# Sixteen experts of a gathered feed-forward block in one stage, with gathers issued between scatters

**Profiler page.** How to read it: one execution, slowest core, us unless ns; L and a number is a source line. 1 busy time by engine, 2 the same in 40 slices (tenths; PEclk the granted TensorE clock), 3 DMA queues, 4 the chain that set the end, 5 groups by cost and what they waited for, 6 DMA issues and landing times.

```text
span 4209.3 us, 47897 instructions
## 1 busy us (share of the span) xinstructions
PE 3041.7 (72%) x17768; PEld 2101.8 (50%) x17824; DVE 2008.7 (48%) x5360; ACT 1214.9 (29%) x2078; POOL 523.4 (12%) x484
## 2 busy tenths in 40 slices
PE   4254676337678887686887878688787796987868
PEld 3153454236435664462574556445664562575545
DVE  3834544662476425427553352566425427642442
ACT  1012554102242132434222332332132334222242
POOL 0043101015131100003020000031000003020000
PEclk8577888758878789897886988888798897977988
DMA  3032000014001000010100000100000010100000
GB/s 121 9 104 64 6 5 18 29 64 117 17 1 41 1 0 1 1 37 1 40 1 0 1 1 1 37 2 39 1 1 1 1 37 0 40 1 1 1 1 36
DMA packets 48572, 92.35 MB, mean 22 GB/s; under 512 B 4160, under 2 KB 36928, under 8 KB 46272
## 3 DMA queue, kind: packets, MB, share of 16 engines
q1 hardware_dynamic: 37104, 80.72, 5.4%
q0 software_dynamic: 11264, 8.92, 1.5%
HBM read 78.88 MB, written 12.32 MB: 22 GB/s over the span
## 4 chain that ended last, share of the span: by engine, by line
PE 57%; DVE 24%; ACT 8%; DMA 4%; issue 4%; POOL 1%; SPq 1%; DVEq 1%; POOLq 1%; ACTq 0%; another core or an unknown queue 0%
PE bank L366 10%; PE bank L353 9%; PE bank L311 3%; DVE arena L2182 3%; DVE arena L1738 2%; PE bank L355 2%; DVE arena L983 2%; DMA between<-x_out 2%; PE bank L2240 2%; PE bank L2302 1%; PE bank L1830 1%; PE bank L1831 1%; PE bank L1840 1%; DMA between<-arena 1%; DVE arena L1684 1%
## 5 line engine op out<-in xcount | busy, mean ns | idle before, releaser
L366 PEld LDWEIGHTS bank<-weights_page,arena 128*128 128x128 f32 x3200 | 419.7, 193 | 202.7 <-issue 168.0
L366 PE MATMUL bank<-weights_page,arena 128*128 128x128 f32 x3200 | 426.1, 277 | 10.0 <-DVE arena L410 5.4
L353 PE MATMUL bank<-nT,weights_page 128*128 128x512 f32 x800 | 427.0, 618 | 0.0
L311 PE MATMUL bank<-ident_bf 128*128 128x256 bf16 x1440 | 249.9, 354 | 196.0 <-SPq L115 174.6
L302 POOL TENSOR_TENSOR arena<-arena,weights_sb 128x4 f32<-128x4 f32 x64 | 64.6, 1009 | 2379.2 <-DVE arena L288 1824.1
L532 DVE SCALAR_TENSOR_TENSOR x_res<-bank,arena,x_res 128x128 f32<-128x128 f32 x512 | 143.7, 344 | 349.5 <-PE bank L366 349.5
L311 PEld LDWEIGHTS bank<-ident_bf 128*128 128x128 bf16 x1440 | 177.3, 126 | 261.7 <-issue 207.2
L390 ACT ACTIVATE arena<-bank,weights_sb 128x512 f32<-128x512 f32 x288 | 197.8, 687 | 287.8 <-PE bank L353 287.1
L892 PE MATMUL bank<-arena,weights_sb 128*128 128x512 f32 x128 | 111.3, 967 | 136.1 <-DVE arena L993 136.1
L320 ACT COPY nT<-bank 128x512 f32<-128x512 f32 x60 | 35.1, 585 | 564.3 <-PE bank L314 564.3
L410 DVE SCALAR_TENSOR_TENSOR arena<-bank,weights_page,arena 128x512 f32<-128x512 f32 x128 | 96.1, 750 | 170.3 <-ACT arena L395 154.5
(11 more groups left out here) (519 smaller groups left out, 6241.1 us busy)
## 6 DMA issues: line engine op xcount, KB each, us to landing
arena<-L_experts SPq DMA_DIRECT2D x32, 768.0 KB, 4.4
weights_page<-weights_L3f SPq DMA_DIRECT2D x16, 1024.0 KB, 8.0
weights_page<-weights_L1f SPq DMA_DIRECT2D x20, 788.0 KB, 6.7
x_next<-between SPq DMA_DIRECT2D x18, 256.0 KB, 2.9
weights_sb<-weights_resident SPq DMA_DIRECT2D x7, 631.5 KB, 7.9
between<-x_out SPq DMA_DIRECT2D x12, 256.0 KB, 2.4
weights_page<-weights_first SPq DMA_DIRECT2D x4, 678.0 KB, 9.5
n_and_scores<-arena SPq DMA_DIRECT2D x8, 288.0 KB, 2.4
```

The lines of the kernel that those rows point to most:

```text
L311: nc.tensor.matmul(bank[:, 0:2 * P], k.identb[:, 0:P], k.identb[:, 0:2 * P], start=True, stop=True)
L353: ins = nc.tensor.matmul(k.bank[u % 2][:, :], self.first(u), self.src[:, :], start=True, stop=True)
L366: ins = nc.tensor.matmul(out, self.h[u % 2][:, t * P:(t + 1) * P], self.down(u), start=(i == 0 and t == 0), stop=last and not self.extra, ...
```

**Old kernel.**

| what | before |
| --- | --- |
| median of the timed runs | 4213.9 us |
| the profiled execution: its own time, its span | 4211.14 us, 4209.3 us |
| busy: TensorE, VectorE, ScalarE, GpSimd | 72%, 48%, 29%, 12% of the span |
| mean granted clock of TensorE | 0.82 |
| first pass of the experts: first gather, end of the last queue reset | 227.0 us, 373.6 us |
| a unit: products to the units (line 1830, line 1831), down (line 1840) | 0.43, 0.43, 0.44 us |
| Gelu (line 1871), product (line 1893), scaling (line 1880) | 383, 421, 344 ns |
| read of one expert's weights, issue to landing | 4.4 us (median) |
| read queue and indirect queue, share of 16 DMA engines, in 200 to 480 us | 13.7%, 11.0% |

**Task.**

```python
C = int(T * F_C / E)                       # 2048 * 2.0 / 16 = 256
scores = jax.nn.softmax(flat_x @ gate_w.T, axis=-1).T
topk_weight, topk_idx = jax.lax.top_k(scores, C)
xg = flat_x[topk_idx]
g = jnp.einsum('ecd,eid->eci', xg, Wg)
u = jnp.einsum('ecd,eid->eci', xg, Wu)
h = jax.nn.gelu(g, approximate=False) * u
eo = jnp.einsum('eci,edi->ecd', h, Wd) * topk_weight[..., None]
flat_out = jnp.zeros_like(flat_x).at[topk_idx.reshape(-1)].add(eo.reshape(-1, d))
...
x = x + 0.5 * _L0_ffn_ref(_layernorm(x, axis=-1), ...)
x = x + _L0_attn_ref(_layernorm(x, axis=-1), ...)
x = x + 0.5 * _L0_ffn_ref(_layernorm(x, axis=-1), ...)
```

**Modification.** All sixteen experts are in one stage, with offsets fixed in the program instead of taken from a loop register; the copies of the index list and of the scores fall away. GpSimd issues the gathers of three experts, and then, behind the two scatters of expert j, the gathers of expert j + 3. TensorE runs two units ahead instead of one, with three buffers for `a`, `h` and the banks of the units, and issues the turn of the next expert's rows at unit 0 instead of unit 1. There are three weight buffers instead of two.

```diff
@@ -1760,54 +1760,60 @@
 class Experts:
 
 
+
+
+    AHEAD = 3
+    DEEP = 3
+
     def __init__(self, kit, index):
         self.k, self.index = kit, index
         mem = Arena(kit)
-        self.idx = mem(2 * BATCH).bitcast(U32)
-        self.rows = mem(BATCH, 2, NEXT)
-        self.w = [mem(WE) for _ in range(2)]
+        self.rows = mem(NE, 2, NEXT)
+        self.w = [mem(WE) for _ in range(3)]
         self.nT = [mem(CAP) for _ in range(2)]
-        self.a = [mem(CAP) for _ in range(2)]
-        self.h = [mem(CAP) for _ in range(2)]
-        self.score = mem(BATCH, 2)
-        self.out = mem(BATCH, 2, D)
-
-    UNITS = [(j, u) for j in range(BATCH) for u in range(4)]
-
-    def sync(self, sp, i, weights):
+        self.a = [mem(CAP) for _ in range(self.DEEP)]
+        self.h = [mem(CAP) for _ in range(self.DEEP)]
+        self.out = mem(NE, 2, D)
+
+    UNITS = [(j, u) for j in range(NE) for u in range(4)]
+
+    def sync(self, sp, weights):
         k = self.k
-        for j in range(BATCH):
-            if j >= 2:
-                sp.wait_ge(k.sem("down_done"), 4 * (j - 1))
-            sp.dma_start(self.w[j % 2], weights[bass.ds(i * BATCH + j, 1)].rearrange("o p n -> p (o n)"))\
-                .then_inc(k.sem(f"expert_w{j % 2}"), 16)
-
-    def gpsimd(self, pool, i, n_ext, dst):
+        for j in range(NE):
+            if j >= 3:
+                sp.wait_ge(k.sem("down_done"), 4 * (j - 2))
+            sp.dma_start(self.w[j % 3], weights[j:j + 1].rearrange("o p n -> p (o n)"))\
+                .then_inc(k.sem(f"expert_w{j % 3}"), 16)
+
+    def gpsimd(self, pool, n_ext, dst):
         k, nc = self.k, self.k.nc
-        pool.wait_ge(k.sem("idx"), 1)
-        for j in range(BATCH):
+
+        def gather(j):
             for h in range(2):
                 c = 2 * j + h
                 nc.gpsimd.indirect_dma_start(self.rows[:, j, h, :], None, n_ext,
-                                             bass.IndirectOffsetOnAxis(ap=self.idx[:, c:c + 1], axis=0))\
+                                             bass.IndirectOffsetOnAxis(ap=self.index[:, c:c + 1], axis=0))\
                     .then_inc(k.sem(f"gathered{j}"), 16)
-        n = 0
-        for j in range(BATCH):
+
+        for j in range(self.AHEAD):
+            gather(j)
+        for j in range(NE):
             pool.wait_ge(k.sem("expert_out"), j + 1)
+            if j:
+                pool.wait_ge(k.sem("added"), 32 * j)
             for h in range(2):
                 c = 2 * j + h
-                if h == 0 and n:
-                    pool.wait_ge(k.sem("added"), 16 * n)
-                nc.gpsimd.indirect_dma_start(dst, bass.IndirectOffsetOnAxis(ap=self.idx[:, c:c + 1], axis=0),
+                nc.gpsimd.indirect_dma_start(dst, bass.IndirectOffsetOnAxis(ap=self.index[:, c:c + 1], axis=0),
                                              self.out[:, j, h, :], None, compute_op=ALU.add)\
                     .then_inc(k.sem("added"), 16)
-                n += 1
-        pool.wait_ge(k.sem("added"), 16 * n)
+            if j + self.AHEAD < NE:
+                gather(j + self.AHEAD)
+        pool.wait_ge(k.sem("added"), 32 * NE)
 
         pool.drain()
         pool.dma_reset(range(k.first, k.last + 1))
 
-    def tensor(self, pe, i):
+    def tensor(self, pe):
         k, nc, b = self.k, self.k.nc, self.k.bank
 
         def turn(j):
@@ -1822,11 +1828,11 @@
             j, u = self.UNITS[n]
             if u == 0:
                 pe.wait_ge(k.sem("expert_nT"), j + 1)
-                pe.wait_ge(k.sem(f"expert_w{j % 2}"), 16 * (j // 2 + 1))
-            if n >= 2:
-                pe.wait_ge(k.sem("h_ready"), n - 1)
-            o = b[n % 2]
-            w = self.w[j % 2]
+                pe.wait_ge(k.sem(f"expert_w{j % 3}"), 16 * (j // 3 + 1))
+            if n >= self.DEEP:
+                pe.wait_ge(k.sem("h_ready"), n + 1 - self.DEEP)
+            o = b[n % self.DEEP]
+            w = self.w[j % 3]
             nc.tensor.matmul(o[:, 0:CAP], w[:, u * P:(u + 1) * P], self.nT[j % 2], start=True, stop=True)
             nc.tensor.matmul(o[:, CAP:2 * CAP], w[:, 512 + u * P:512 + (u + 1) * P], self.nT[j % 2],
                              start=True, stop=True).then_inc(k.sem("up_ready"), 1)
@@ -1837,22 +1843,22 @@
             if u == 0 and j >= 2:
                 pe.wait_ge(k.sem("expert_out"), j - 1)
             for h in range(2):
-                ins = nc.tensor.matmul(b[4 + j % 2][:, h * D:(h + 1) * D], self.h[n % 2][:, h * P:(h + 1) * P],
-                                       self.w[j % 2][:, 1024 + u * D:1024 + (u + 1) * D],
+                ins = nc.tensor.matmul(b[4 + j % 2][:, h * D:(h + 1) * D], self.h[n % self.DEEP][:, h * P:(h + 1) * P],
+                                       self.w[j % 3][:, 1024 + u * D:1024 + (u + 1) * D],
                                        start=(u == 0 and h == 0), stop=(u == 3), skip_group_check=True)
             ins.then_inc(k.sem("down_done"), 1)
 
         turn(0)
-        up(0)
-        for n in range(len(self.UNITS)):
-            j, u = self.UNITS[n]
-            if u == 1 and j + 1 < BATCH:
+        for n in range(self.DEEP - 1):
+            up(n)
+        for n, (j, u) in enumerate(self.UNITS):
+            if u == 0 and j + 1 < NE:
                 turn(j + 1)
-            if n + 1 < len(self.UNITS):
-                up(n + 1)
+            if n + self.DEEP - 1 < len(self.UNITS):
+                up(n + self.DEEP - 1)
             down(n)
 
-    def scalar(self, act, i):
+    def scalar(self, act):
         k, nc, b = self.k, self.k.nc, self.k.bank
 
         def keep(j):
@@ -1863,38 +1869,33 @@
 
         keep(0)
         for n, (j, u) in enumerate(self.UNITS):
-            if u == 2 and j + 1 < BATCH:
+            if u == 1 and j + 1 < NE:
                 keep(j + 1)
             act.wait_ge(k.sem("up_ready"), n + 1)
-            if n >= 2:
-                act.wait_ge(k.sem("h_ready"), n - 1)
-            nc.scalar.activation(self.a[n % 2], b[n % 2][:, 0:CAP], ACT.Gelu).then_inc(k.sem("a_ready"), 1)
-
-    def vector(self, dve, i):
-        k, nc, b, own = self.k, self.k.nc, self.k.bank, self.k.own["dve"]
-        nc.vector.tensor_copy(self.idx, self.index[:, bass.ds(i * 2 * BATCH, 2 * BATCH)]).then_inc(k.sem("idx"), 1)
+            if n >= self.DEEP:
+                act.wait_ge(k.sem("h_ready"), n + 1 - self.DEEP)
+            nc.scalar.activation(self.a[n % self.DEEP], b[n % self.DEEP][:, 0:CAP], ACT.Gelu)\
+                .then_inc(k.sem("a_ready"), 1)
+
+    def vector(self, dve):
+        k, nc, b = self.k, self.k.nc, self.k.bank
 
         def finish(j):
             dve.wait_ge(k.sem("down_done"), 4 * (j + 1))
             for h in range(2):
                 ins = nc.vector.tensor_scalar(self.out[:, j, h, :], b[4 + j % 2][:, h * D:(h + 1) * D],
-                                              self.score[:, j, h:h + 1], 0.5, ALU.mult, ALU.mult)
+                                              self.rows[:, j, h, D + j:D + j + 1], 0.5, ALU.mult, ALU.mult)
             ins.then_inc(k.sem("expert_out"), 1)
 
         for n, (j, u) in enumerate(self.UNITS):
-            if u == 0:
-                dve.wait_ge(k.sem(f"gathered{j}"), 32)
-                own.step(nc.vector.tensor_copy(
-                    self.score[:, j, :], self.rows[:, j, :, D:][:, :, bass.ds(i * BATCH + j, 1)]
-                    .rearrange("p h o -> p (h o)")))
             dve.wait_ge(k.sem("a_ready"), n + 1)
-            if n >= 2:
-                dve.wait_ge(k.sem("down_done"), n - 1)
-            nc.vector.tensor_tensor(self.h[n % 2], self.a[n % 2], b[n % 2][:, CAP:2 * CAP], ALU.mult)\
-                .then_inc(k.sem("h_ready"), 1)
+            if n >= self.DEEP:
+                dve.wait_ge(k.sem("down_done"), n + 1 - self.DEEP)
+            nc.vector.tensor_tensor(self.h[n % self.DEEP], self.a[n % self.DEEP], b[n % self.DEEP][:, CAP:2 * CAP],
+                                    ALU.mult).then_inc(k.sem("h_ready"), 1)
             if u == 1 and j >= 1:
                 finish(j - 1)
-        finish(BATCH - 1)
+        finish(NE - 1)
 
 
 class L0Ffn:
@@ -1934,14 +1935,13 @@
             k.end(eng, name)
         if listed:
             listed()
-        with eng.Fori(0, NE // BATCH) as i:
-            if name == "sp":
-                self.experts.sync(eng, i, self.dram["L0_experts"])
-            elif name == "pool":
-                self.experts.gpsimd(eng, i, n_ext, dst)
-            else:
-                method(self.experts)(eng, i)
-            k.end(eng, name)
+        if name == "sp":
+            self.experts.sync(eng, self.dram["L0_experts"])
+        elif name == "pool":
+            self.experts.gpsimd(eng, n_ext, dst)
+        else:
+            method(self.experts)(eng)
+        k.end(eng, name)
 
 
 def l0ffn_weights(i, tiles, spread):

```

**After the run.** Run time went up by 2.0%.

After the change the kernel takes 4297.2 us (median of 4 runs, 4294.52 to 4306.78) against 4214.15 us: 1.0197 times the time before, 95% interval 1.0155 to 1.0238, so it is slower, by 83 us. The profiled execution after has a span of 4305.0 us, 95.7 us more than before.

The account below looks back on a forecast made before the run. The gather loop bounds each expert pass: head at 237 us, seven pairs 106, last two experts 11, ending work 9, so 363 us, 10 to 11 sooner; two passes save some 21 us, giving 4193 us, range 4150 to 4232.

Parts of the forecast that it names:

- the gap between the two halves: First expert pass: TensorE idle from 284.2 to 308.5 us while scatters land, queue resets, gathers are awaited; claimed to be removed.
- what the change would save without the loop: Per expert pass, removing the gap and shrinking the final scatter backlog would alone save 28 to 30 us.
- the backlog of scatters behind the last matmul: End of the pass: starting scatters after six gathers, not sixteen, would shrink about 12 us to one pair, about 5 us.
- GpSimd's 6.2 us per expert: Expert stage: GpSimd's own work per expert, 6.2 us, claimed not to be the limit.
- a loop through the gather: Expert stage: gather of expert j+3 follows the scatters of j; TensorE wants it at the head of j+2.
- 7.8 to 8.7 us from an output to the landing: GpSimd, from output of j: two scatters, then two gathers, summed as 0.3 + 3.7 + 1.25 + 2.5 to 3.4 us.
- how many experts share one trip: Expert stage: two experts need 6.5 + 8.3 + 0.4 = 15.2 us, where TensorE alone would need about 11.5.
- four units of 1.31 us plus Gelu, product and scaling: Within an expert: its output comes some 6.5 us after the head of that same expert.
- its way to a slower kernel: Waits of about 4 us lower the clock: 2.5 us more per expert pair, 35 us, 4228 us; slower by over 1%: 0.10.
- the deeper units: TensorE in the expert stage: running more units ahead gains little, since matmuls already stand nearly back to back.

**Why the prediction was wrong.**

**The outcome and its cause.** The prediction said 4193 us, 10 to 11 us won in each of the two passes; measured was 4297.2 us, with 46.7 us lost in the first pass and 42.8 in the second. The cause is a closed loop of latencies that turns once for every expert: the output of an expert waits, through the order of ScalarE's program, for the gather of the expert two further on; that gather stands on GpSimd behind the scatters of the expert just before, which wait for that one's output. A trip takes 11.6 us, while TensorE needs 5.5 us for an expert when it waits for nothing (from turn to turn in the kernel with all gathers first). With nothing but ScalarE's copy moved behind one Gelu the kernel took 4229.7 us instead of 4297.2; with gathers four experts ahead instead of three it took 4173.6 us.

**Right: the gap between the two halves goes.** Before, TensorE did nothing but one turn for 24.3 us there. With one stage and all gathers first the kernel took 4189.6 us, 0.9942 times the time before. The single stage with its third buffers is a small gain.

**Too high: what the change would save without the loop.** The prediction gave 28 to 30 us per pass. With gathers four experts ahead, where the loop no longer holds GpSimd up, the first pass took 132.6 us against 146.6 before, 14.0 us less. Two terms were wrong. The prediction let the backlog of scatters behind the last matmul shrink from 12 to 5 us; it was 9.9 us after the change and 13.8 us with four ahead, since several pairs are left and each waits for the one before it (5.9 to 6.1 us a pair). And it took GpSimd's 6.2 us per expert as no limit, though TensorE needs less: with four ahead the pairs of scatters came 7.0 us apart.

**Right in kind: there is a loop through the gather.** The prediction saw that a gather three experts ahead, issued behind the scatters, comes too late for the turn, and counted 7.8 to 8.7 us from an output to the landing. One trip of the trace has 282.34 to 292.10 us for it, 9.8 us, since the second gather landed 4.4 us after its start and not 2.5 to 3.4. With the mean landing of the first pass, 3.8 us, it is 9.2 us. The range had been taken from the shortest and the median gather before the change; the longest there took 6.2 us. The late landings go with the reads of the next weights: with no such read in flight these gathers landed after 2.5 to 2.7 us, with one in flight beside them after 3.0 to 4.9. No run moved the reads alone, so this is read from the traces only.

**The step that failed: how many experts share one trip.** The prediction let an output come 6.5 us after the head of its own expert, "four units of 1.31 us plus Gelu, product and scaling", and from this had two experts in each trip of 15.2 us. It followed TensorE's order alone. VectorE scales expert j - 1 only behind the product of unit 1 of expert j, which needs the Gelu of that unit, and the changed ScalarE program has the copy of the turned rows of expert j + 1 ahead of that Gelu. The diff showed this: the copy moved from unit 2 to unit 1. With it the output of j - 1 waits for the gather of j + 1, and each trip carries one expert. The trace shows ScalarE idle for 7.03 us ahead of such a copy, with the products of the Gelu behind it made before. The Trainium skill (PSUM — Partial Sum Buffer, Engine vs sequencer instructions) states that the queues of ScalarE, VectorE and GpSimd are strict FIFO. This trace agrees: the Gelu started at 256.81 us, right behind the copy. In all, a trip cost 11.6 us per expert where 7.6 had been counted. The count alone was 2.8 us of these 4.0: with the copy moved behind the Gelu, and so two experts in a trip, it was 8.8 us, and the first pass took 158.4 us instead of 193.3. That is 34.9 of the 57 us by which the pass was longer than forecast; the rest is the terms that follow.

**Mis-sized even with two experts in a trip.** With the copy moved, the loop is the one that the prediction had described, and it took 17.6 us for two experts (8.8 each), not 15.2. Two terms were short: the landing (3.7 us on average from the start of the second gather, against 2.95 in the middle of the prediction's range), and the products, part of which run at the low clock behind each wait (a pair of gate or up products 0.85 us instead of 0.43). From the turn to the end of the scaling 8.5 us went by on average (8.0 to 9.5 in seven trips) where 6.9 had been counted. That kernel took 4229.7 us, close to the 4228 us that the prediction had given for its way to a slower kernel, where waits let the clock fall. The mechanism is real, but the agreement is in part luck: the clock cost some 1.6 us for two experts, not 2.5, and the late landings made up the rest. Nor is the clock what made the change slow: with 30 extra matmuls ahead of each wait the granted clock was 1.00 in the middle of the pass and the kernel still took 4276.9 us. The Trainium skill (TensorE: Matmul & The Clock Gate, What's actually happening) tells of two states, 1.2 and 2.4 GHz, between which activity decides; the rows here agree, with pairs of 0.85 us behind a wait and 0.43 us some microseconds later.

**Overlooked, and small.** The drain of GpSimd ahead of the reset of its queue took 2.67 us behind a stage of eight experts (32 gathers and scatters) and 5.29 us behind one of sixteen (64). One long drain costs what the two short ones did, so merging the stages doesn't save it. And the deeper units did speed up TensorE: 5.5 us from turn to turn with all gathers first, against 6.2 before. Little came of it, as the prediction had said: in that kernel the scatters, not TensorE, set the end of the pass, 42.6 us after the last matmul.

**What to carry to other kernels.**

When a transfer is issued only behind the result of an earlier item, write the loop down through every engine, each in the order of its own program, and count how many items one trip carries; the time per item is the trip divided by that count. Here one instruction standing ahead of another on ScalarE, an engine that was 28% busy, took the count from two to one and cost 67 us. Set the distance of a prefetch so that the trip divided by the items that it carries is less than the work of the busiest engine. With four experts ahead that was 11.6 / 2 = 5.8 us (an estimate) against GpSimd's 6.4, and the loop no longer bound; with three it did. And see what else is in flight when a transfer on the loop starts: here it was the read of the next weights.

**What the runs showed of the hardware.**

- The drain of GpSimd ahead of the reset of its queue was longer with more indirect transfers in the stage: 2.67 us for 32, 5.28 to 5.29 us for 64, in every kernel run here. The line of the reset behind it took 0.17 us after the change.
- Extra matmuls that kept the granted clock at 1.00 in the middle of the pass won 20 us, about three times the 6.5 us at most that had been expected from the turns. The larger part of what the trace has of it is an earlier landing of the gathers (3.5 us against 3.8 on average), which goes with earlier reads of the weights.
- A second gather behind two scatters landed 2.6 to 4.9 us after its start in the first pass after the change, while GpSimd's own time for issuing it was 0.98 us. With the copy moved, 14 such gathers with no read of weights in flight landed after 2.52 to 2.66 us, and 12 with a read issued 0.9 us ahead after 3.71 to 4.12 us. That the read delays the gather is read from the traces; no run changed the reads alone.
